# Embedding tower on one core: the loads of the layer weights and the issue of the last gathers tied to other points of the program

### Which function is being tuned?

```python
def reference(r_dense_proj, ids, tbl_0, ..., tbl_25, W_top1, b_top1, W_top2, b_top2, W_top3):
    e = jnp.stack([tbl_0[ids[:, 0]], ..., tbl_25[ids[:, 25]]], axis=1)      # 512 x 26 x 128
    all_vecs = jnp.concatenate([r_dense_proj[:, None, :], e], axis=1)       # 512 x 27 x 128
    interactions = jnp.einsum('bnd,bmd->bnm', all_vecs, all_vecs)
    rows, cols = np.triu_indices(27, k=1)
    z = jnp.concatenate([r_dense_proj, interactions[:, rows, cols]], axis=1)
    h = jnp.concatenate([z, r_dense_proj], axis=1)                          # 512 x 607
    h = jnp.maximum(h @ W_top1 + b_top1, 0.0)                               # 512 x 512
    h = jnp.maximum(h @ W_top2 + b_top2, 0.0)                               # 512 x 256
    return h @ W_top3                                                       # 512 x 1
```

### Which lines change?

The loads of the first layer's pair weights (three of 256 KB) leave their place behind the tables of the seventh round. They and the other weights go out behind the tables of the last round, each group when a given number of one-hot matrices has been made (42, 46, 50, then 54, then 60 of 68). ScalarE splits two of the three weight thirds in the last round in place of one. Gathers 12 to 44 wait for no one-hot matrix any more; gathers 42 to 55 are issued in four shares, after the turn and the second turn of the first two tiles' layers, where before 42 to 44 went out earlier.

```diff
-AFTER_HOT = {n: 2 * n - 3 if n < 12 else 21 + (15 * (n - 12)) // 11 for n in range(4, 45)}
-IN_LAYER1 = {45: 0, 50: 1}
-IN_LAYER2 = {48: 0, 54: 1}
+AFTER_HOT = {n: 2 * n - 3 for n in range(4, 12)}
+
+W1_AFTER_HOT = [42, 46, 50]
+DENSE_W1_AFTER_HOT = 54
+W2_AFTER_HOT = 60
+IN_LAYER1 = {42: 0, 48: 1}
+IN_LAYER2 = {46: 0, 53: 1}
...
-                if r == NR - 2:
-                    for k in range(THIRDS):
-                        sp.dma_start(w1_raw[:, k, :], ins["w1_pairs"][k]).then_inc(w1_landed[k], 16)
+            for k in range(THIRDS):
+                sp.wait_ge(hot_made, W1_AFTER_HOT[k])
+                sp.dma_start(w1_raw[:, k, :], ins["w1_pairs"][k]).then_inc(w1_landed[k], 16)
+            sp.wait_ge(hot_made, DENSE_W1_AFTER_HOT)
             sp.dma_start(w1_dense[:], W1[0:D, :]).then_inc(dense_w1_landed, 16)
             sp.dma_start(w1_second[:], W1[D + NPAIRS:D + NPAIRS + D, :]).then_inc(dense_w1_landed, 16)
+            sp.wait_ge(hot_made, W2_AFTER_HOT)
             sp.dma_start(second[:], ins["second"]).then_inc(second_landed, 16)
             sp.dma_start(w2_raw[:], W2.rearrange("(k p) n -> p k n", p=P)).then_inc(w2_landed, 16)
...
                     if r == NR - 1:
-                        split_w1(THIRDS - 1)
+                        for k in range(1, THIRDS):
+                            split_w1(k)
...
-                    if NR - THIRDS <= r < NR - 1:
-                        split_w1(r - (NR - THIRDS))
+                    if r == NR - 2:
+                        split_w1(0)
```

### What did one profiled run look like?

How to read it: one execution, slowest core, us unless ns; L and a number is a source line. 1 busy time by engine, 2 the same in 40 slices (tenths; PEclk the granted TensorE clock), 3 DMA queues, 4 the chain that set the end, 5 groups by cost and what they waited for, 6 DMA issues and landing times.

```text
span 135.9 us, 3354 instructions
## 1 busy us (share of the span) xinstructions
PE 109.5 (81%) x1428; PEld 82.5 (61%) x1428; DVE 80.4 (59%) x157; ACT 47.6 (35%) x90; POOL 62.0 (46%) x67
## 2 busy tenths in 40 slices
PE   4999999999369099999769854895977959749963
PEld 4755566788246078888556742474865747648742
DVE  5989999997050699999359844313450245233311
ACT  2236538286010663772195442021020401230130
POOL 7488887878775377787561002705037230000000
PEclk9999999999955959999999999599599999995999
DMA  3999999999999993121210000101002010000000
GB/s 58 239 240 207 260 291 250 263 245 253 229 229 307 201 324 85 39 58 41 58 43 22 5 5 5 39 19 30 13 5 63 19 43 0 0 5 5 0 0 1
DMA packets 7086, 14.27 MB, mean 105 GB/s; under 512 B 1992, under 2 KB 3396, under 8 KB 7072
## 3 DMA queue, kind: packets, MB, share of 16 engines
q1 hardware_dynamic: 4972, 10.14, 30.8%
q0 software_dynamic: 1792, 3.67, 10.7%
q10 hardware_dynamic: 308, 0.26, 0.6%
HBM read 14.06 MB, written 0.00 MB: 103 GB/s over the span
## 4 chain that ended last, share of the span: by engine, by line
PE 58%; DVE 12%; issue 9%; another core or an unknown queue 8%; ACT 7%; DMA 4%; ACTq 1%; DVEq 0%
PE fill_ps L573 12%; PE fill_ps L567 11%; PE gram_ps L607 9%; DVE hot L475 7%; PE fill_ps L593 5%; DMA tab_raw<-in_tbl 4%; PE l_ps L630 3%; PE fill_ps L660 3%; DVE tab_lo L478 3%; ACT vec L257 2%; PE l_ps L633 2%; PE l_ps L634 2%; PE l_ps L637 2%; PE fill_ps L661 2%
## 5 line engine op out<-in xcount | busy, mean ns | idle before, releaser
L362 POOL DMA_INDIRECT gathered<-in_tbl,ids_sb x56 | 59.4, 1061 | 47.3 <-issue 15.3
L475 DVE TENSOR_SCALAR hot<-ids_bc,row_id 125x512 fp32r<-125x512 int16 (+1 forms) x68 | 39.6, 624 | 13.8 <-remote 13.3
L567 PE MATMUL fill_ps<-hot,tab_hi 125*128 125x512 f32 x102 | 36.2, 437 | 9.6 <-ACT vec L257 5.8
L573 PE MATMUL fill_ps<-hot,tab_lo 125*128 125x512 f32 x102 | 35.2, 428 | 0.1
L567 PEld LDWEIGHTS fill_ps<-hot,tab_hi 125*128 125x128 f32 x102 | 19.9, 200 | 18.7 <-ACT vec L257 6.4
L385 ACT CAST tab_hi<-tab_raw 125x256 fp32r<-125x256 f32 (+1 forms) x34 | 16.9, 522 | 31.7 <-remote 13.9
L607 PE MATMUL gram_ps<-vec 128*32 128x27 f32 x1024 | 15.3, 198 | 9.6 <-issue 8.8
L573 PEld LDWEIGHTS fill_ps<-hot,tab_lo 125*128 125x128 f32 x102 | 19.0, 200 | 6.5 <-DVE tab_lo L478 1.0
L607 PEld LDWEIGHTS gram_ps<-vec 128*32 128x32 f32 x1024 | 12.4, 113 | 13.9 <-issue 13.1
L478 DVE TENSOR_TENSOR tab_lo<-tab_raw,tab_hi 125x256 fp32r<-125x256 f32 (+1 forms) x34 | 18.6, 548 | 1.3 <-ACT tab_hi L385 1.2
L500 DVE COPY_PREDICATED pairs<-second,gram_ps 128x104 f32<-128x104 int32 x16 | 4.4, 272 | 21.2 <-ACT pairs L430 21.1
(11 more groups left out here) (53 smaller groups left out, 83.3 us busy)
## 6 DMA issues: line engine op xcount, KB each, us to landing
tab_raw<-in_tbl SPq DMA_DIRECT2D x8, 448.0 KB
tab_raw<-in_tbl SPq DMA_DIRECT2D x3, 560.0 KB
ids_bc<-in_ids_hot SPq DMA_DIRECT2D x4, 256.0 KB
gathered<-in_tbl,ids_sb POOLq DMA_INDIRECT x56
w_raw<-in_w_pairs SPq DMA_DIRECT2D x3, 256.0 KB
ids_bc<-in_ids_hot SPq DMA_DIRECT2D x4, 128.0 KB
w_raw<-in_W_top SPq DMA_DIRECT2D x1, 512.0 KB
tab_raw<-in_tbl SPq DMA_DIRECT2D x8, 52.0 KB
```

Source lines behind the costliest of these rows:

```text
L362: pool.indirect_dma_start(out=gathered[:, n % GSLOTS, j, :], out_offset=None, in_=tables[f], in_offset=bass.IndirectOffsetOnAxis(ap=ids_sb ...
L475: nc.vector.tensor_scalar(hot[0:HP, (PIECE * c + k) % HOTS, 0:n, :], ids_bc[0:HP, slot, 0:n, :], row_id[0:HP, j:j + 1], None, ALU.is_equal ...
L567: nc.tensor.matmul(into, tab_hi[0:HP, c % PSLOTS, f, k * D:(k + 1) * D], hot[0:HP, (PIECE * c + k) % HOTS, f, :], start=(i == 0 and k == 0 ...
L573: used = nc.tensor.matmul(into, tab_lo[0:HP, c % PSLOTS, f, k * D:(k + 1) * D], hot[0:HP, (PIECE * c + k) % HOTS, f, :], start=False, stop ...
```

### How fast was the old version?

| | before |
|---|---|
| time, median of 3 runs | 140.01 us (138.55 to 141.44) |
| profiled execution, its own time | 137.75 us |
| its span in the profile | 135.9 us |
| granted TensorE clock, mean | 0.925 |
| PE / DVE / ACT / POOL busy | 109.5 / 80.4 / 47.6 / 62.0 us |
| DMA moved | 14.27 MB, HBM read at 103 GB/s over the span |

### What was predicted before the run?

TensorE was taken as the bound up to 75 us, except in one stretch with full DMA engines, and again after it. The sum was 140.0 less about 3.5, so 136.5 us, range 131.5 to 140.8.

### Faster or slower?

Change in run time: +6.5%.

The change made the kernel slower: 149.35 us (median of 10 runs, 146.68 to 152.71) against 139.23 us of the kernel before in the same runs; ratio 1.065, 95% interval 1.055 to 1.075. The ratio is that of the faster runs alone, since the runs of both kernels fall into a faster and a slower state. The profiled spans are 146.9 and 135.9 us. The last one-hot product ends at 83.2 us where it ended at 74.4 us, so 8.8 of the 11.0 us are lost in the rounds.

What follows compares the result with a forecast made beforehand.

Steps and rivals of the forecast that it cites:

- I read it as a late transfer: Sixth round of tables: VectorE's start at 45.41 us, after 5.82 us of idling, was put down to a late transfer.
- The pair-weight loads, 3.2 us of full DMA: Stretch with full DMA engines: moving three 256 KB loads behind 45 us starts the sixth round up to 3.2 us sooner.
- the term of 3.5 us: Whole kernel: the sum of the expected gain, about 3.5 us off 140.0 us.
- The prediction's own alternative: Sixth round: if loads are served strictly in order, the weights were never ahead of it and nothing is won.
- What follows is TensorE-bound: After the sixth round's stretch: TensorE is the bound, so the gain there reaches the kernel's end.
- Freeing the gathers does little: Gathers from the twelfth on: GpSimd waited on one-hot matrices essentially once, 3.53 us before gather 27, so little gain.
- The slower way: Rounds: freed gathers compete with late tables, widening TensorE's gaps by some 3 us, to 143 us; slower had chance 0.10.
- The last gathers have room at the layers: Layers behind the rounds: the gathers of the last tile still have room there; no size given.
- the weight split falls in idle time: ScalarE: the extra weight split, about 0.6 us, falls in idle time.

Runs made afterwards that it cites:

- run 27: Not a run label: "in this run 27 of 28" counts gaps. The run is the change plus three GpSimd clears after every fifth gather, 140.26 us.

### Why was the prediction wrong?

The main cause of the loss: gathers 12 to 35 now go out as one unbroken row, one every 1.25 to 1.33 us, and during such a row TensorE's signals ("piece used", "bank filled") reach VectorE, ScalarE and GpSimd up to 21 us late. The change removed the wait of gather 27 on the 41st one-hot matrix, which was the only break of the row in that stretch of the kernel before. With the freed gathers alone the kernel took 148.87 us against 139.62 us before and VectorE idled 10.11 and 12.80 us in the rounds; with the late weights alone it took 140.51 us.

- *"VectorE starts the sixth round only at 45.41 us ... I read it as a late transfer."* This is the step that failed. Full DMA engines in the same stretch made it plausible, but in the kernel after they run at 36 to 87 GB/s at 48 to 55 us and VectorE starts still later, at 52.93 us. The trace of the kernel before already spoke against it. The loads of the sixth round went out from 19.15 to 21.24 us, and the last landing of them that the trace records is at 30.4 us, 15 us before VectorE went on. ScalarE and VectorE went on at the same instant, and twice (VectorE at 37.57 and 45.41 us), though the one wants a table and the other ids; what they have in common is TensorE's signal. These are lines of the kernel before, of the SP queue and of ScalarE:

```profile
19.15 0.35 SPq L301 DMA_DIRECT2D ids_bc<-in_ids_hot  x1
19.54 1.70 SPq L309 DMA_DIRECT2D tab_raw<-in_tbl  x4
...
28.88 2.60 SPq L320 DMA_DIRECT2D w_raw<-in_w_pairs  x3
```
```profile
37.57 0.62 ACT L385 CAST tab_hi<-tab_raw 125x512 fp32r<-125x512 f32 x1 [3.56 <-remote]
45.39 1.14 ACT L385 CAST tab_hi<-tab_raw 125x512 fp32r<-125x512 f32 x2 [7.20 <-remote]
```

- *The pair-weight loads, 3.2 us of full DMA, are in the way of the sixth round.* They were not: moving them alone changed the time from 139.62 to 140.51 us, inside the spread of the runs, so the term of 3.5 us does not show. The prediction's own alternative, that the weights never were ahead of the sixth round, holds: their loads went out at 28.88 us, after the sixth round's, and beside that the round was not waiting for a load.
- *What follows is TensorE-bound, so a gain in the rounds reaches the end.* It did not. With the late weights alone the rounds of the profiled execution ended 4.6 us sooner than before, and with the gathers spaced by GpSimd's clears 10.0 us sooner, but the spans were 136.4 and 135.7 us against 135.9 us. In the first of these TensorE ran behind the rounds at a granted clock of 0.85 in place of 0.92; in the second the late gathers ran beside the products of pairs. Nor was TensorE the bound of all the other rounds: it idled 2.10 us before 69.11 us in the kernel before.
- *"Freeing the gathers does little: GpSimd waited ... essentially once, 3.53 us."* The count was right and the conclusion wrong, and this is the step that missed the loss. A wait was priced by the time it costs the waiting engine; this one let the held-up signals of another engine through. When GpSimd spaced its gathers with clears of a spare tile, no signal was late in the rounds and the one-hot products ended at 64.4 us, where they end at 83.2 us with the change and at 74.4 us before it; the kernel then took 138.42 us.
- *The slower way, freed gathers competing with the late tables, +3 us.* Right part of the change, wrong mechanism, and too small. With a break of the row placed at 33.6 us the signals were through 1.7 us later while the tables were still loading at full rate (share 1.06 at 31 to 36 us), and a second hold-up arose at 50 to 64.7 us with the DMA engines at a share of 0.29.
- *The last gathers have room at the layers, the weight split falls in idle time.* Nothing in the runs speaks against it: the late weights alone are neutral in time. About 2 of the 11 us between the two profiled spans lie behind the rounds and were not traced to a cause.

What the trace settles beside the runs: the counts themselves rise late, and the held ones rise together. With the freed gathers alone six of them rise within 0.31 us, from 57.61 to 57.92 us, for work that ended between 33.69 and 49.17 us. Signals of VectorE were not held in that stretch: it began two matrices at 42.89 us, and the product that needs the first of them starts at 43.79 us.

Not settled: by which path the row of gathers delays TensorE's signals, and whether TensorE sends them late or they are held on their way to the count. Nor did any run part the issuing of gathers on GpSimd from their traffic in the DMA engines; the spaced gathers thin out both. Signals began to come late some 6 to 14 gathers after a row had reached the pace of 1.25 to 1.33 us; no run measured what sets that number. The first hold-up begins near 29 us, where the instruction queues move two packets, but that is not needed for one, since the second hold-up of the run with the early break had no such packet.

On how the trace hides this, the Trainium skill, page "Perfetto Trace Analysis", section "Summary: the profiler window per engine type", says that a TensorE row's end is estimated and that the travel of its signal is not in the row. This case's trace agrees: after the change the fifth round's second piece ends at 33.8 us by its row, and those who wait for it start at 52.9 us.

### What carries over to other kernels?

When several engines start at the same instant after a long idle, look for the one signal they share and compare it with the end of the work that sends it, before reading the gap as bandwidth. A long row of GpSimd gathers without breaks can stall engines that have nothing to do with the gathers, as it did here; try breaking it after a few, and remember that a wait which looks cheap or useless may be such a break. Test a pacing wait by putting a break of the engine's own in its place, which does not hang on the signal in question. Follow a gain in one stage to the end of the kernel before counting it: here 10 us won in the rounds were gone at the end.

### What was not expected of the hardware?

- TensorE's signals were late by up to 24.0 us (freed gathers alone: a piece ends at 33.7 us by its rows, VectorE starts at 57.70 us), and by 0.04 us where no long row was under way (after the change a piece ends at 61.83 us and VectorE starts at 61.87 us). The Trainium skill, page "TensorE: Matmul & The Clock Gate", section "The cost: per-tile semaphore tail", models the tail of matmuls that raise semaphores as 25 ns, 4.7 ns a tile and 26.3 ns an increment. The prompt signals here are of that order, the held-up ones are nowhere near it.
- One kernel can have very different times: with the single wait at gather 27 its runs were from 135.75 to 149.99 us. The slowest is the one that was traced, and it has the long hold-up; that the others lack it is not shown.
- TensorE's products of pairs halt beside gathers too. In the run with a break after every fifth gather they went out five or six at a time, mostly with about 0.4 us of idling between the groups, while gathers were issued, and 47 in 0.86 us while GpSimd cleared its tile. In the trace of the kernel before 12 of the 13 gaps of this kind (0.25 to 0.9 us from one product to the next) fall on a gather or the 0.3 us behind it, in this run 27 of 28.
- GpSimd's clears and VectorE's one-hot matrices slow each other: a clear of 384 columns took 0.87 us beside them and 0.43 us after 65 us, and two one-hot matrices took 1.72 us beside the clears, 1.42 us without. So the spacing came out at 2.24 us a gather, and not at the 1.8 us that was meant.
